# One wait of the tensor engine per product, six rows normalised by GpSimd, and a weight product moved ahead of a spread in the fill

## The diff under test

PE waits once per product, at its start, for all four low chunks of the group, and no more for the high ones. POOL normalises rows 4 to 9 in place of ACT (4 to 7 in the fill, 8 and 9 in slot -1, where it also makes their halves whole). In the fill PE makes the third of four products for Wvo ahead of the spread of rhs's inverse scales, and DVE makes the first low part of Wvo ahead of the column scales.

```diff
 
             return (u + ahead) // 2 if isinstance(u, int) else (u - r) // 2 + (r + ahead) // 2
 
+        def pooled(t):
+
+            return isinstance(t, int) and GT <= t < 10
+
         def by_dma(u, r, ahead):
 
             return not (isinstance(u, int) and u + ahead < 2 * GT)
...
             def turn_chunk(u, r):
                 c = (r + 6) % GT
                 g = ((r + 6) // GT) % 2
-                wait(pe, xn_done, u + 6 - c + GT)
+                pe.wait_ge(xn_pooled if g == 1 else xn_done, GT)
                 wait(pe, scan_done, u + 5)
                 for j in range(GT):
                     last = pe.transpose(XT_ps[r % 2][:, j * P:(j + 1) * P], xn[:, g * GT + j, c * P:(c + 1) * P], ident[:, :])
...
                 pe.wait_ge(wr_ready, 3)
                 turn_maxima()
                 turn_chunk(*of(3, 6))
+                pe.wait_ge(wvo_ready, 1)
+                multiply_wvo(2)
                 pe.wait_ge(colscale_ready, 1)
                 spread(R_ps, colinv).then_inc(inverse_spread, 1)
                 pe.wait_ge(wr_ready, 2)
                 turn(wr_in, 3, wr_banks, wr_turned)
-                pe.wait_ge(wvo_ready, 1)
-                multiply_wvo(2)
                 pe.wait_ge(wvo_ready, 2)
                 multiply_wvo(3)
                 turn_chunk(*of(4, 6))
...
                 pe.wait_ge(wr_ready, 4)
                 spread(F_ps, colscale).then_inc(scale_spread, 1)
 
-            def fp32_product(bank, hi, lo, w_hi, w_lo, g, j, hi_done, lo_done, group_end, out=slice(0, H)):
+            def fp32_product(bank, hi, lo, w_hi, w_lo, g, j, lo_done, group_end, out=slice(0, H)):
                 cols = slice(j * P, (j + 1) * P)
+                if j == 0:
+                    wait(pe, lo_done, group_end)
                 for c in range(HC):
-                    if j == 0:
-                        wait(pe, hi_done, group_end - HC + c + 1)
-                        wait(pe, lo_done, group_end - HC + c + 1)
                     pe.matmul(bank[:, out], hi[:, g, c, cols], w_hi[:, c, out], start=(c == 0), stop=False)
                     pe.matmul(bank[:, out], hi[:, g, c, cols], w_lo[:, c, out], start=False, stop=False)
                     last = pe.matmul(bank[:, out], lo[:, g, c, cols], w_hi[:, c, out], start=False, stop=(c == HC - 1))
...
                     sigmoid_f(u + 1, r + 1)
                 if live(u, 2):
                     integers(u, r)
-                if live(u, 10):
+                own = live(u, 10) and not pooled(u + 10)
+                if own:
                     normalise(u, r)
                 if live(u, 1):
                     receptance(u, r)
                 if live(u, 5):
                     upper_r(u, r)
                     upper_v(u, r)
-                for v, q in split_tiles(u, r):
-                    split_upper(v, q)
+                if own:
+                    split_upper(u, r)
                 if live(u, 6):
                     row_scales(u, r)
                 if live(u, 4):
...
                 magnitudes(wr_in, 1, wr_loaded, qT)
                 copy_wo(2)
                 copy_wo(3)
-                normalise(*of(4, 10))
                 rhs_magnitudes()
                 upper_wr(0)
                 upper_r(*of(0, 5))
...
                 upper_v(*of(0, 5))
                 upper_wr(2)
                 scale_rows(*of(0, 4))
-                normalise(*of(5, 10))
                 upper_wvo(0)
                 upper_v(*of(1, 5))
                 upper_r(*of(1, 5))
...
                 scale_rows(*of(1, 4))
                 mix_x_v(*of(2, 5))
                 row_scales(*of(3, 6))
+                upper_wvo(1)
                 act.wait_ge(inverse_spread, 1)
                 act.copy(rinv[:, :], R_ps[:, :]).then_inc(rinv_ready, 1)
-                upper_wvo(1)
-                normalise(*of(6, 10))
                 upper_wr(3)
                 mix_x_r(*of(3, 5))
                 mix_x_v(*of(3, 5))
                 upper_r(*of(2, 5))
                 integers(*of(0, 2))
-                normalise(*of(7, 10))
                 upper_wvo(2)
                 upper_r(*of(3, 5))
                 upper_v(*of(2, 5))
...
                 act.wait_ge(scale_spread, 1)
                 act.copy(rscale[:, :], F_ps[:, :]).then_inc(rscale_ready, 1)
                 upper_wvo(3)
-                normalise(*of(8, 10))
 
             fill()
             each_slot(act, slot)
...
 
             def row_maximum(u, r):
                 ja, ga = (r + 6) % GT, ((r + 6) // GT) % 2
-                wait(dve, xn_done, u + 7)
+                if pooled(u + 6):
+                    dve.wait_ge(xn_pooled, u + 7 - GT)
+                elif filling(u):
+                    dve.wait_ge(xn_done, u + 7)
+                else:
+                    wait(dve, xn_done, u + 1)
                 dve.tensor_reduce(amax[:, ga, ja:ja + 1], xn[:, ga * GT + ja, :], AX_X, ALU.max,
                                   apply_absolute_value=True).then_inc(amax_done, 1)
 
...
                 lower_wr(2)
                 fold_maxima(2)
                 row_sums(*of(8, 12))
+                lower_wvo(0)
                 row_maximum(*of(4, 6))
                 column_scales()
-                lower_wvo(0)
                 scan(*of(2, 5))
                 mix_r_in(*of(2, 5))
                 mix_v_in(*of(2, 5))
...
                 pool.tensor_copy(row_halves(r, 0, first), row_bits(r, 0, first)).then_inc(pool_split, 1)
 
             def slot(u, r):
+                if isinstance(u, int) and u == -1:
+                    first_rows()
+                    lower_r(u, r)
+                    row_factors(*of(11, 12))
+                    return
 
                 if live(u, 0) and not ending(u):
                     wait(pool, sf_done, u + 1)
...
                     lower_r(u, r)
                 if live(u, 12) and (r + 12) % 2 == 1:
                     row_variances(u, r)
-                for v, q in split_tiles(u, r):
-                    split_lower(v, q)
+                if live(u, 10):
+                    split_lower(u, r)
                 if live(u, 12) and (r + 12) % 2 == 1:
                     row_roots(u, r)
                 if live(u, 0) and not ending(u):
...
                 if live(u, 12) and (r + 12) % 2 == 1:
                     row_shifts(u, r)
 
+            def normalise(t):
+                j, g = t % GT, (t // GT) % 2
+                pool.wait_ge(rstd_done, t // 2 + 1)
+                pool.tensor_scalar(xn[:, t % (2 * GT), 0:H], x_sb[:, t, :], rstd[:, g, j:j + 1], nmr[:, g, j:j + 1],
+                                   ALU.mult, ALU.add).then_inc(xn_pooled, 1)
+
+            def first_rows():
+
+                for t in range(2 * GT, 10):
+                    normalise(t)
+                    pool.wait_ge(xn_pooled, t + 1 - GT)
+                    pool.tensor_copy(row_halves(t - 10, 0, HC), row_bits(t - 10, 0, HC)).then_inc(pool_split, 1)
+
             def fill():
                 row_factors(*of(1, 12))
                 row_factors(*of(3, 12))
                 row_factors(*of(5, 12))
+                normalise(4)
+                normalise(5)
                 row_factors(*of(7, 12))
+                normalise(6)
+                normalise(7)
                 lower_r(*of(0, 5))
                 lower_v(*of(0, 5))
                 lower_r(*of(1, 5))
```

More of the change, by code:

```diff
@@ L171, in mixer_kernel @@
         wr_ready, wvo_ready, wq_ready = sem("wr_ready"), sem("wvo_ready"), sem("wq_ready")
-        bn_part, stats_done = sem("bn_part"), sem("stats_done")
+        bn_part, stats_done, xn_pooled = sem("bn_part"), sem("stats_done"), sem("xn_pooled")
         rstd_step, rstd_done = sem("rstd_step"), sem("rstd_done")
@@ L277, in store_halves @@
                 g = t // GT
-                sp.wait_ge(act_split, t - 2 * GT + 1)
+                if not pooled(t):
+                    sp.wait_ge(act_split, t - 9)
                 sp.wait_ge(pool_split, t - 2 * GT + 1)
@@ L455, in slot @@
                     wait(pe, sr_done, u + 1)
-                    fp32_product(R_ps, r_hi, r_lo, wr_hi, wr_lo, g, j, r_hi_done, r_lo_done, group_end).then_inc(R_done, 1)
+                    fp32_product(R_ps, r_hi, r_lo, wr_hi, wr_lo, g, j, r_lo_done, group_end).then_inc(R_done, 1)
                     if isinstance(u, int) and u == -1:
@@ L461, in slot @@
                         for h in range(2):
-                            fp32_product(last_banks[h], v_hi, v_lo, wvo_hi, wvo_lo, g, j, v_hi_done, v_lo_done, group_end,
+                            fp32_product(last_banks[h], v_hi, v_lo, wvo_hi, wvo_lo, g, j, v_lo_done, group_end,
                                          slice(h * HALF, (h + 1) * HALF)).then_inc(VO_half, 1)
                     else:
-                        fp32_product(VO_ps, v_hi, v_lo, wvo_hi, wvo_lo, g, j, v_hi_done, v_lo_done, group_end).then_inc(VO_done, 1)
+                        fp32_product(VO_ps, v_hi, v_lo, wvo_hi, wvo_lo, g, j, v_lo_done, group_end).then_inc(VO_done, 1)
```

(2 more changed lines are left out.)

## The program it belongs to

```python
xn = layernorm(x)                      # x: 8 x 2048 x 512, f32
# recurrent mixer: state scan over the 2048 rows of each batch
d = exp(-exp(time_decay)); prev[t] = state before row t; state = xn[t] + state * d
v_in = xn * mix_v + prev * (1 - mix_v)
r_in = xn * mix_r + prev * (1 - mix_r)
s = sigmoid(r_in @ Wr.T) * ((v_in @ Wv.T) @ Wo.T)
# int8 product: rows of xn and columns of rhs scaled by abs-max / 127 and rounded
f = (q(xn) @ q(rhs)) * lhs_scale * rhs_scale
out = x + s * silu(f)
```

## Baseline

| | |
|---|---|
| time, median of 3 runs | 834.19 us |
| the profiled execution's own time | 833.85 us |
| its span | 831.8 us |
| PE busy | 808.6 us (97%) |
| DVE busy | 779.2 us (94%) |
| ACT busy | 779.0 us (94%) |
| POOL busy | 760.6 us (91%) |
| chain that ended last, by engine | POOL 54%, DMA 15%, issue 14%, PE 10%, ACT 5% |

### One profiled run, no edit

One profiled execution on the slowest core, in us unless ns is written; L12 is line 12 of the kernel. 1 busy time (PEld: TensorE's weight loads), 2 busy tenths in 40 slices (PEclk: granted clock), 3 DMA queues, 4 the chain that ended last, 5 costly groups with the idle time before them and its releaser, 6 DMA issues.

```text
span 831.8 us, 14504 instructions
## 1 busy us (share of the span) xinstructions
PE 808.6 (97%) x3709; PEld 366.2 (44%) x3709; DVE 779.2 (94%) x1258; ACT 779.0 (94%) x1360; POOL 760.6 (91%) x900
## 2 busy tenths in 40 slices
PE   3999999999999999999999999999999999999998
PEld 3544444444444444444444444444444444444444
DVE  7989999999999999999999999999999999999973
ACT  6989999999999999999999999999999999999862
POOL 2669999999999999999999999999999999999885
PEclk9999999999999999999999999999999999999999
DMA  9247877877777777767777777777777777776421
GB/s 323 70 116 187 177 198 191 188 194 194 196 189 194 196 189 195 197 184 198 200 194 190 189 202 186 199 197 192 191 191 201 188 196 194 188 191 159 127 72 56
DMA packets 252802, 151.34 MB, mean 182 GB/s; under 512 B 202460, under 2 KB 202728, under 8 KB 252776
## 3 DMA queue, kind: packets, MB, share of 16 engines
q1 hardware_dynamic: 252752, 151.05, 68.5%
q10 hardware_dynamic: 24, 0.01, 0.0%
HBM read 37.75 MB, written 65.01 MB: 124 GB/s over the span
## 4 chain that ended last, share of the span: by engine, by line
POOL 54%; DMA 15%; issue 14%; PE 10%; ACT 5%; SPq 1%; DVE 1%; POOLq 1%; ACTq 0%; DVEq 0%
POOL gate L981 14%; POOL gate L985 12%; POOL r_lo L935 11%; DMA xT<-split_rows 8%; DMA split_rows<-halves 6%; POOL x_sb L996 6%; POOL halves L975 4%; POOL rstd L957 4%; ACT gate L573 1%; PE R_ps L427 1%; PE R_ps L429 1%; PE R_ps L428 1%; PE VO_ps L429 1%; PE F_ps L441 1%; PE VO_ps L428 1%
## 5 line engine op out<-in xcount | busy, mean ns | idle before, releaser
L427 PE MATMUL R_ps<-wr_hi,r_hi 128*128 128x512 f16 x512 | 194.0, 379 | 5.4 <-ACT gate L577 2.4
L429 PE MATMUL R_ps<-wr_hi,r_lo 128*128 128x512 f16 x512 | 194.0, 379 | 0.0
L428 PE MATMUL R_ps<-wr_lo,r_hi 128*128 128x512 f16 x512 | 194.0, 379 | 0.0
L427 PE MATMUL VO_ps<-wvo_hi,v_hi 128*128 128x512 f16 x512 | 193.6, 378 | 0.3 <-DVE gate L816 0.2
L428 PE MATMUL VO_ps<-wvo_lo,v_hi 128*128 128x512 f16 x512 | 193.6, 378 | 0.0
L429 PE MATMUL VO_ps<-wvo_hi,v_lo 128*128 128x512 f16 x512 | 193.6, 378 | 0.0
L985 POOL TENSOR_TENSOR gate<-gate 128x512 f32<-128x512 f32 x127 | 162.0, 1276 | 18.2
L981 POOL TENSOR_TENSOR gate<-gate 128x512 f32<-128x512 f32 x127 | 161.9, 1275 | 16.9 <-ACT gate L573 15.9
L996 POOL TENSOR_TENSOR x_sb<-x_sb,gate 128x512 f32<-128x512 f32 x127 | 162.0, 1275 | 0.3
L736 DVE TENSOR_TENSOR_SCAN state<-XT,state,xT 128x512 f32<-128x512 f32 x120 | 153.4, 1279 | 6.1 <-ACT W L521 5.6
L935 POOL TENSOR_TENSOR r_lo<-r,r_hi 128x512 f16<-128x512 f32 x128 | 148.7, 1161 | 9.8 <-ACT r_hi L526 9.8
(11 more groups left out here) (130 smaller groups left out, 1241.3 us busy)
## 6 DMA issues: line engine op xcount, KB each, us to landing
x_sb<-in_L_attn_x_dram SPq DMA_DIRECT2D x128, 256.0 KB, 2.8
out_dram<-x_sb SPq DMA_DIRECT2D x127, 256.0 KB, 2.5
split_rows<-halves SPq DMA_DIRECT2D x120, 256.0 KB, 2.2
yT<-y SPq DMA_TRANSPOSE x128, 2.4
xT<-split_rows SPq DMA_TRANSPOSE x120, 3.3
gate<-in_L_attn_Wo_dram SPq DMA_DIRECT2D x1, 1024.0 KB, 8.1
state<-in_L_attn_Wv_dram SPq DMA_DIRECT2D x1, 1024.0 KB, 10.6
gate<-in_L_attn_Wr_dram SPq DMA_DIRECT2D x1, 1024.0 KB, 12.7
```

The source lines that it names most:

```text
L427: pe.matmul(bank[:, out], hi[:, g, c, cols], w_hi[:, c, out], start=(c == 0), stop=False)
L428: pe.matmul(bank[:, out], hi[:, g, c, cols], w_lo[:, c, out], start=False, stop=False)
L429: last = pe.matmul(bank[:, out], lo[:, g, c, cols], w_hi[:, c, out], start=False, stop=(c == HC - 1))
```

## Expected

PE and POOL were taken as both nearly full, POOL setting the steady rate and PE alone the end. 834.2 + 1 (groups) + 1.2 (end) + 1 (fill) = 837.4 us, within 832.5 to 842.

## Measured

Run time stayed within half a per cent, up by 0.27%.

The changed kernel takes 836.38 us (median of 20 runs, 833.71 to 838.48), the kernel before 834.31 us in as many runs beside it. The ratio is 1.0027, with a 95% interval of 1.0017 to 1.0037: slower by about 2.3 us.

The account below looks back on a forecast made before the run.

Parts of the forecast that it names:

- the single wait moves PE 2 us behind POOL: First tile of a group: the product starts only after the fourth chunk, so PE runs up to 2.05 us later against POOL.
- Not paid per group; nothing to 0.1 us each, 1 us in all: Steady part: POOL sets the rate, so the shift is not paid per group; what is left totals 1 us.
- At the end about 1.2 us or a little more: End, where PE alone sets the pace: shift paid once, r_lo's end at 781.01 against PE's start at 779.80.
- The fill's net at 1 us lost: Fill: POOL's later scaling, slide and added rows against ACT's lost normalisations and wait; net 1 us lost.
- about 1 us of idle on POOL behind ACT's wait: Fill: POOL had about 1 us idle behind ACT's 3.23 us wait for its row factors.
- a slide of POOL: Fill: POOL's scaling of rhs starts some 2.6 us later, and all POOL work behind it slides too.
- the strongest way to the other side: Early slots: ACT, freed of its wait, mixes earlier, gaining 3 us; 832.4 us, or 831; faster by over 0.3%: 0.13.
- The product for Wvo ahead of the spread: Fill: the third product, 3.60 us, precedes the spread POOL's scaling of rhs waits for, delaying that scaling some 2.6 us.
- PE now wants the first group's r_lo whole: Fill: the first group's r_lo and v_lo slide with POOL, and PE wants them whole before its first products.

## Afterwards

### Why the prediction was right, and which of its terms were not

The forecast was 837.4 us, +3.2 us, slower; measured are 836.38 us, a ratio of 1.0027. Direction and range were right, and so was the main cause, but the sum came out near by two errors that met, which is luck: the single wait cost more than forecast, and the fill gained where a loss was forecast.

**The main cause: the single wait moves PE 2 us behind POOL. Right.** POOL and PE are both nearly full. POOL delivers the last of the four low chunks of a group, r_lo, just in time: at the middle of the kernel before it ended at 415.76 us, 1.90 us after the first matmul of the product that needs it, and the nine matmuls on the first three chunks ran meanwhile. With one wait at the front the product starts at 415.62, 0.06 us behind r_lo's end at 415.56. Putting the old waits back turned the changed kernel's 1.0027 into 0.9977; the single wait alone, on the kernel before, gave 1.0038; two waits, of which the second stands ahead of the fourth chunk's matmuls, gave 0.9982. It is the place of the last wait that costs, not the number of waits.

**"Not paid per group; nothing to 0.1 us each, 1 us in all". Supported by the traces, not by a run of its own.** From the last r_lo ahead of tile 16 to the one ahead of tile 112, 24 groups, the four kernels with the single wait took 585.0 to 586.4 us (mean 585.6), and the four whose fourth chunk is waited for at its use 585.1 to 586.1 (mean 585.7). The shift is taken up early and carried.

**"At the end about 1.2 us or a little more". The mis-sized term.** The forecast read it as the distance from r_lo's end (781.01 us) to PE's start (779.80) at tile 120, the start of the last group but one. But by then nothing could be won back: the changed PE's last wait for r_lo was one group earlier, at tile 116, where its product started at 757.45 us in place of 755.14, and it ran from there at 24.17 us per group to an end 1.82 us later. The whole term, with 1 us for the groups, was put at 2.2 us; the single wait alone measured 3.2 us, on top of POOL's rows and the old fill order 3.0 us (0.9964 to 1.0000), and with the new order 4.2 us (0.9977 to 1.0027). The 2 us of shift is what the traces show plainly; in the three pairs of traces that differ in this wait alone the last tile starts 1.49, 2.02 and 3.18 us later. A part of the rest is probably PE's clock, which the forecast had no term for. With the single wait PE idles 2.2 us at tile 12 for r_lo, in every trace, and in one of four its clock then fell to half and the group took about 1.5 us longer than in the others (25.99 us against 24.44 to 24.57). Over all executions the mean granted clock was 0.996 or less in 30 of 51 with the single wait, in 5 of 36 of the variants whose fourth chunk is waited for at its use, and in 7 of 53 of the kernel before run beside them; in each of the four kernels with the single wait these executions were on average 1.3 to 1.6 us longer than its others. From these shares I estimate some 0.7 us on the mean. Where the clock fell in the executions without a trace is not known, and no run separates this part; the intervals of about 1.3 us on either side of each ratio allow for what is left.

**"The fill's net at 1 us lost". Wrong in sign.** The new order and POOL's rows together, with the old waits, took 832.11 us, ratio 0.9977: 1.9 us won. Its parts:

- POOL's rows are a gain of 3.0 us (0.9964), the change's best part. How they gain is read from the traces; no run moves rows 8 and 9 without the other four. ACT no longer stands idle for 3.23 us ahead of row 8, waiting for POOL's row factors with the mixing of the next chunk queued behind it. It mixes at 42.1 to 42.7 us in place of 46.23, and POOL spends on two rows (0.77 us to normalise and 1.04 us to split each) part of what had been 4.86 us of idle ahead of its next r_lo. The forecast had counted about 1 us of idle on POOL behind ACT's wait; the kernel before has these 4.86 us, and 0.85 us more ahead of the first gate. With these rows alone POOL's first gate came at 52.36 us in place of 54.60. From the start of its scaling of rhs to that gate POOL took 18.26 to 18.29 us in all six kernels with these rows, and 20.99 and 21.01 in the two without: 2.7 us. The forecast held this against a slide of POOL and let the slide win; it named this path as the strongest way to the other side, at 3 us, and that is the size that it has.
- The product for Wvo ahead of the spread was seen as a loss, rightly. POOL's scaling of rhs started 1.76 us later, not 2.6: one reason is that PE came to this point earlier (30.61 us) than the forecast took from the old trace. With the low part of Wvo's first chunk moved too, as one step with it, it costs 1.1 us with the old waits (0.9964 to 0.9977, within the intervals' reach of nothing) and 2.3 us with the single wait (1.0000 to 1.0027).
- Whether the new order and the single wait make each other worse is not shown: the intervals cover the difference of 2.3 and 1.1 us. The forecast did say that PE now wants the first group's r_lo whole. With the new order that r_lo came at 42.53 us; PE idled 2.72 us for it and then worked at half its clock until past 46 us, which stretched the 12 matmuls for tile 0 by 1.7 us. Little of that reached POOL: from its scaling of rhs to the end of the last r_lo ahead of tile 4 it took 34.43 us in the two traces with this fall of the clock and 34.23 to 34.25 in the four others with POOL's rows, 0.2 us.

So +2.2 us for the wait and +1 for the fill were forecast where about +4.2 and -1.9 were measured; the sums are +3.2 and +2.3.

### What to carry to other kernels

A consumer that takes its inputs one by one can start while the last is still being made; merging its waits into one at the front gives that overlap away, and here, with consumer and producer about equally full, the shift of 2 us was not won back in 128 tiles. Before merging waits, read from the trace when the last input comes relative to the start of the work on it, and leave its wait where that input is used: here, two waits per product in place of eight cost nothing that could be measured (0.9982 and 0.9977, each to about 0.0015). Look also at the idle stretches that a merged wait makes on PE: here its clock fell behind some of them. Ask also of work that is moved between engines what queues behind it, not only how long it takes, for an in-order engine that waits for a small input holds back everything after it.

### What the runs showed of the hardware

PE's granted clock fell behind a single idle stretch in three traces. In the changed kernel it was full up to 43 us, PE having idled from about 39.9 to 42.67; then it was at 0.50 to 0.52 from 43 to 46, and back at 1.00 from 47 on. The kernel with chunk waits at the last three groups, whose fill is the same, shows the same fall, with 0.50 from 43 to 45. In the kernel with the old fill order, where PE was busy all through 40 to 42 us, it stayed at 1.00. With the single wait alone it was at 0.50 from 123 to 126 us, behind 2.19 us of idle; in the changed kernel and in the one with the old fill order it stayed at 1.00 behind 2.21 us of idle at the same tile. So the same gap brings the fall in one execution and not in another. Matmuls started 0.42 to 0.43 us apart at the lower level and 0.216 us at the higher one. The Trainium skill, "TensorE: Matmul & The Clock Gate", section "Part 1: The HAM clock gate", has two states in its table, 1.2 and 2.4 GHz, set by how busy PE has been recently. The traces agree on the two levels.

POOL's one-input operation on 128 x 512 f32 elements took 0.77 us, its two-input one 1.27 us, and ACT's for the same rows 0.81 us. The Trainium skill, "GPSIMD Engine Reference", section "4.1 Engine selection", says that one-input work runs there at about line rate and two-input work about twice as slowly as on VectorE. On the first no run here has the same operation on both engines; 0.77 us beside ACT's 0.81 does not speak against it. The second agrees roughly: v_lo on 128 x 512 elements took 1.16 us on POOL and 0.69 us on VectorE (DVE), 1.7 times, though DVE took its f32 input from PSUM (Y_ps).
